# Three reorderings behind attention in a one-core decoder layer

## The edit

ScalarE issues the root of group 2 between the two heads' copies of `z_t` in the step (GROUPS, 1) and no longer ahead of both. TensorE computes `unit(0, 3)` between `token_ranks(2, ...)` and the wait for `rank_taken`, and no longer behind convolution 5; VectorE takes its product in the matching place. In the tail the additions of sums are dealt out anew over the shared chunks, and the addition (2, 1) goes behind `shared_add`; the stores of the groups are issued in the order 0, 3, 1, 2.

```diff
@@ stores, SyncE
-            for j in (0, 1, 3, 2):
+            for j in (0, 3, 1, 2):
                 if j < GROUPS - 1:
                     sp.wait_ge(comb_done, comb_at(SUMS - 1, j))
@@ behind attention, TensorE
             conv(3, 5)
             pe.wait_ge(y_taken, FILTERS * last + 4)
             token_ranks(2, banks[1])
+            unit(0, 3)
             pe.wait_ge(rank_taken, 3)
             conv(5, 6)
-            unit(0, 3)
             conv(6, 9)
             unit(0, 4)
@@ attention step, ScalarE
                     for i in range(4):
                         h = i % 2
-                        if i == 2 and p == 1 and g == GROUPS:
+                        if i == 3 and p == 1 and g == GROUPS:
                             root((g - 2) * GB, (g - 1) * GB)
@@ behind attention, VectorE
             route_place(2, banks[1])
+            shared_mult(0, 3)
             conv(5, 6)
-            shared_mult(0, 3)
             conv(6, 9)
@@ tail, VectorE
-                for nth, j in {1: ((0, 3), (0, 0)), 2: ((0, 1), (0, 2)), 3: ((1, 3), (1, 0), (1, 1)),
-                               4: ((1, 2), (2, 3), (2, 0)), 5: ((2, 1),)}.get(i, ()):
+                for nth, j in {1: ((0, 3), (0, 0)), 2: ((0, 1), (0, 2), (1, 3)), 3: ((1, 0), (1, 1), (1, 2)),
+                               4: ((2, 3),), 5: ((2, 0),)}.get(i, ()):
                     combine(nth, j)
             dve.wait_ge(comb_done, comb_at(SUMS - 1, GROUPS - 1))
             shared_add(GROUPS - 1)
+            combine(SUMS - 1, 1)
             combine(SUMS - 1, 2)
```

## What the kernel has to compute

```python
x = x + attention(layernorm(x))            # 16 heads of 128, rotary, causal softmax, W_O

# second part, v = layernorm(x), x1 = x2 = ctx, 16 filters, 8 x 8 ranks
kv  = vr[:, :, :, None, :] * x2r[:, :, None, :, :]
y   = irfft(rfft(kv, n=fft) * k_f, n=fft)[..., :L] + kv * skip
x   = x + einsum('bhijl,bhil->bhjl', y, x1r)

# third part, h = layernorm(x)
probs = softmax(h @ gate_w.T);  topk_w, topk_idx = top_k(probs, 4)
topk_w = topk_w / topk_w.sum(-1)
shared = silu_mul(h @ shared_gate_up.T) @ shared_down.T * sigmoid(h @ shared_gate_vec.T)
sparse = sum over e of (silu_mul(h @ w_gu[e].T) @ w_d[e].T) * combine[:, e]
x = x + shared + sparse
```

## The kernel as it stood

| what | value |
| --- | --- |
| time, median of 3 | 970.07 us |
| profiled execution, its own time | 968.15 us |
| its span | 966.3 us, 18710 instructions |
| busy: TensorE (PE), VectorE (DVE), ScalarE (ACT), GpSimd (POOL) | 935.6, 761.1, 392.9, 407.4 us |
| chain that ended last | PE 89%, DVE 6%, DMA 2%, issue 1%, ACT 1% |
| granted clock: 642 to 650, 650 to 654, 654 to 662 us | 1.00, 0.57, 1.00 |
| granted clock: 712 to 720, 720 to 730, 730 to 740 us | 1.00, 0.66, 1.00 |
| PE busy from 780 to 940 us (the slots) | 159.39 of 160 us |
| DVE, last addition of sums (L1832) | 961.99 to 963.21 us |

### Profiler output for the unedited kernel

One profiled execution on the slowest core, in us unless ns is written; L12 is line 12 of the kernel. 1 busy time (PEld: TensorE's weight loads), 2 busy tenths in 40 slices (PEclk: granted clock), 3 DMA queues, 4 the chain that ended last, 5 costly groups with the idle time before them and its releaser, 6 DMA issues.

```text
span 966.3 us, 18710 instructions
## 1 busy us (share of the span) xinstructions
PE 935.6 (97%) x6081; PEld 830.0 (86%) x6081; DVE 761.1 (79%) x1692; ACT 392.9 (41%) x1153; POOL 407.4 (42%) x320
## 2 busy tenths in 40 slices
PE   6999999999999999999999999988999999999997
PEld 6788888988888888898888888876887799999985
DVE  6878967877877888777788976677677988888867
ACT  3546444443323444233364332352245444444430
POOL 1312313154412125465213546404725267777760
PEclk9999999999999999999999999999999999999998
DMA  7963297421078932205967450225151277878769
GB/s 272 314 238 144 104 353 281 185 89 65 1 247 301 373 132 89 77 35 184 329 229 281 156 178 23 98 91 213 57 208 65 60 124 131 130 129 133 127 108 321
DMA packets 64846, 161.22 MB, mean 167 GB/s; under 512 B 6640, under 2 KB 40304, under 8 KB 63600
## 3 DMA queue, kind: packets, MB, share of 16 engines
q1 hardware_dynamic: 50304, 140.97, 41.2%
q0 software_dynamic: 14448, 19.05, 12.2%
HBM read 84.72 MB, written 75.27 MB: 166 GB/s over the span
## 4 chain that ended last, share of the span: by engine, by line
PE 89%; DVE 6%; DMA 2%; issue 1%; ACT 1%; SPq 1%; POOL 0%; DVEq 0%; POOLq 0%
PE bank L499 12%; PE bank L729 11%; PE bank L501 11%; PE bank L500 11%; PE bank L747 7%; PE bank L579 6%; PE bank L880 4%; PE bank L565 3%; PE bank L602 3%; PE bank L604 3%; PE bank L603 3%; PE bank L838 2%; PE bank L848 2%; PE bank L548 2%; PE bank L550 2%; PE bank L549 2%
## 5 line engine op out<-in xcount | busy, mean ns | idle before, releaser
L1238 POOL TENSOR_TENSOR rot<-turn 128x512 f32<-128x512 f32 x64 | 93.3, 1458 | 282.7 <-DVE rtotal L1395 216.6
L1406 DVE SCALAR_TENSOR_TENSOR turn<-bank,bqk,trig 128x1024 f32<-128x1024 f32 x128 | 162.2, 1280 | 29.0 <-PE bank L501 25.9
L1301 POOL DMA_INDIRECT sums<-ysb,token_at x79 | 123.0, 1557 | 61.9 <-DMA sums<-ysb,token_at 26.2
L1268 POOL TENSOR_TENSOR kv<-c_t,v_t 128x512 f32<-128x512 f32 x64 | 67.6, 1069 | 132.4 <-PE bank L604 68.9
L729 PE MATMUL bank<-wo,z_t 128*128 128x256 f32 x512 | 115.9, 379 | 0.8 <-ACT z_t L1087 0.8
L499 PE MATMUL bank<-xt_hi,w_hi 128*128 128x512 f32 x256 | 105.4, 412 | 1.7 <-DVE xt_lo L1370 1.7
L729 PEld LDWEIGHTS bank<-wo,z_t 128*128 128x128 f32 x512 | 94.9, 190 | 12.7 <-ACT z_t L1087 1.0
L1079 ACT COPY prob_t<-bank 128x512 f32<-128x512 f32 x64 | 37.5, 586 | 164.5 <-PE bank L565 164.5
L501 PE MATMUL bank<-xt_hi,w_lo 128*128 128x512 f32 x256 | 100.1, 391 | 0.0
L1045 ACT ACTIVATE prob<-prob,negmax 128x128 f32<-128x128 f32 x256 | 99.0, 390 | 2.5 <-DVE negmax L1391 2.4
L1056 ACT COPY v<-bank 128x512 f32<-128x512 f32 x64 | 37.6, 587 | 153.4 <-PE bank L501 153.4
(11 more groups left out here) (191 smaller groups left out, 2328.5 us busy)
## 6 DMA issues: line engine op xcount, KB each, us to landing
xs<-zeros SPq DMA_DIRECT2D x16, 2120.0 KB, 13.6
w_hi<-w_dram SPq DMA_DIRECT2D x24, 768.0 KB, 4.3
w_lo<-w_dram SPq DMA_DIRECT2D x24, 768.0 KB, 7.3
xe_all<-xs SPq DMA_DIRECT2D x79, 132.5 KB
sums<-zeros SPq DMA_DIRECT2D x3, 2176.0 KB, 18.2
raw<-in_wqkv SPq DMA_DIRECT2D x16, 384.0 KB, 4.4
w_dram<-w_hi SPq DMA_DIRECT2D x8, 768.0 KB, 6.6
w_dram<-w_lo SPq DMA_DIRECT2D x8, 768.0 KB, 8.2
```

The lines of the kernel that those rows point to most:

```text
L1238: nc.gpsimd.tensor_tensor(rot[m][1][:], turn[m][1], turn[m][2], ALU.add).then_inc(rot_pool, 1)
L1268: nc.gpsimd.tensor_tensor(kv[f % 4][:], c_t[:, :, ch].unsqueeze(3).to_broadcast(wide), v_t[:, :, ch].unsqueeze(2).to_broadcast(wide), ALU. ...
L1301: nc.gpsimd.indirect_dma_start(sums_dram[s % SUMS], bass.IndirectOffsetOnAxis(ap=token_at[:, s:s + 1], axis=0), ysb[s % YBUFS][:], None, c ...
L1406: last = nc.vector.scalar_tensor_tensor(turn_all[m][:, 2 * i:2 * i + 2, :], qk_bank[2 * m + i][:].unsqueeze(1).to_broadcast([128, 2, GT]), ...
```

## Forecast, written ahead of the run

Behind attention TensorE was taken to set the time, with short waits on chains through other engines. 970.1 + 0.85 (root) - 1.9 (unit) + 0.2 (tail) = 969.2 us, range 967.3 to 971.0 us.

## Timing with the edit

Run time stayed within half a per cent, down by 0.28%.

The changed kernel takes 966.4 us (median of 13 runs, 962.8 to 967.1), the kernel before 969.5 us in the same comparison (13 runs, 966.6 to 971.0). The ratio is 0.9972, with a 95% interval of 0.9961 to 0.9982: 2.7 us faster, between 1.7 and 3.8 us.

The account below looks back on a forecast made before the run.

Parts of the forecast that it names:

- The unit: TensorE's 2.78 us wait for the ranks: the shared unit fills it, convolution 12 then waits for Pool; 1.9 us gained.
- The root: Behind attention: the root comes about 0.85 us later and TensorE's transposes of the normalised tokens wait for it; 0.85 us lost.
- The forecast's fear: Behind the root's gap or at 720 us: half speed grows 3 us, costing 1.5 us, Pool takes back more; 971.5 us.
- The tail: Kernel's end: last shared product starts 1.07 us earlier, VectorE stays busy, stores crowd a little more; 0.2 us lost.

## Afterwards

### Why the prediction was wrong

**What made the kernel faster.** The shared unit, moved into TensorE's wait for the ranks of group 2, is the main cause. With this part alone the kernel took 965.3 us against 967.0 us, ratio 0.9973 (0.9960 to 0.9987), as much as the whole change (0.9972 in one comparison, 0.9981 in another). From the last group's convolution 0 to its convolution 12 the stage takes 38.35 us in the mean of six traces that have the wait and 35.52 us in five that don't. Part of this is work put into idle time, 1.8 us, and the rest is TensorE's clock, to which the forecast gave no term. That clock is the step that failed.

**The unit: right in mechanism, too small in size.** The forecast took 2.78 us of filled wait, gave back about 0.8 us because GpSimd's products for convolutions 12 to 15 come no earlier, and counted 1.9 us (its own rows, 699.29 less 697.3, give 2.0). That is what traces with an equal clock show: 37.27 us down to 35.5 us, 1.8 us, with a new wait of 0.98 us for GpSimd at convolution 12. Its products start 34.2 us behind convolution 0 in the first trace before and 34.3 us in the trace after, so they did come no earlier. What failed is the silent assumption that the wait costs only its own length. In four of the six traces with the wait (two of three of the unchanged kernel) TensorE got half clock for 3.4 us right behind it, mostly on the shared unit's matmuls, and the stage took 38.9 us, 1.6 us more. In none of the five traces with the unit in the wait was the clock below full there. In the mean the term is 2.8 us, not 1.9. The one trace that the forecast rested on was one of the two without this stretch. The Trainium skill, page "TensorE: Matmul & The Clock Gate", in its section on HAM oscillation, tells of matmuls that start slow because TensorE waited for data before them. Four of these six traces agree, with a mean clock of 0.57 from 676 to 680 us in one of the unchanged kernel against 1.00 with the unit moved, and two don't.

The timed runs say the same. In 61 runs of kernels with the unit in the wait the mean clock is 0.9920, in 111 runs without it 0.9902 (standard errors 0.0003 and 0.0002). In the unchanged kernel a run takes about 0.63 us less for each 0.001 of mean clock (969.3 us at 0.988, 966.2 us at 0.993), so this is worth about 1.1 us, an estimate. At equal clock, by the same price, the unit alone gains 1.9 us, the number of the forecast, and the whole change 0.7 us; the rest of the whole's 1.8 us in that comparison is clock. The wait brings the stretch often and not always, and what decides it in one execution is not shown.

**The root: right wait, cost too small.** ScalarE's root (the start of the inverse square root that normalises group 2's tokens) went behind the first head's copy. The forecast said that it comes 0.85 us later there and all of TensorE with it (its own rows, 638.50 and 0.67 less 638.25, give 0.92). Measured against the start of the first head's product it starts 1.80 us behind and not 0.80, and the transposes come 1.0 us later (11.05 us behind the attention product of the step before, against 10.05 us), with a wait of 2.60 us. At equal clock the moved root alone costs 1.5 us (969.1 us against 967.0 us, ratio 1.0020, 1.0006 to 1.0034, mean clock the same), and where traces have one stretch at half clock between 638 and 656 us the stage up to convolution 0 takes 31.0 to 31.2 us with it and 30.0 us without. So it costs 1.0 to 1.5 us. The mean over all traces hides this, 30.84 against 31.11 us: with the root at its old place five of six had two such stretches, with the moved root each of five had one. The timed runs don't bear out that the moved root saves a stretch (mean clock 0.9903 against 0.9902), and the two traces with the root alone moved are of executions with mean clocks of 0.994 and 0.993, which only three of the twelve timed runs reach.

The forecast's fear that the longer gap would lengthen the half clock did not come true. With the gap filled by eleven matmuls one stretch was left, later and behind no gap, and the kernel took 966.7 us, against 966.5 us for the changed kernel in the same comparison.

**The tail: right.** The forecast said that the last shared product starts about 1 us earlier, and that this brings nothing, since VectorE has as many additions behind it, plus 0.2 us for crowded stores. The last addition ends 26.4 us behind the last slot's down product both before and with the tail alone. From that addition to the end it is 3.4 us and not 3.1. With the tail alone the kernel took 968.8 us against 967.0 us, ratio 1.0006 (0.9992 to 1.0021): no gain. The cost is 0.2 us at equal clock and 0.4 us in the means of the traces, both within their scatter.

**The sum and the range.** The forecast summed +0.85, -1.9 and +0.2 us to 0.9 us gained; the traces give +0.3, -2.8 and +0.4, with +0.2 in the slots, 2.0 us gained; the timed runs give 2.7 us (1.7 to 3.8) and, in a second comparison, 1.8 us (0.4 to 3.3). From 970.1 us a gain of 2.0 us would have been 968.1 us and one of 2.7 us 967.4 us, both inside the range. The time fell below it only because the start was too high as well: 970.1 us came from three runs that agreed within 0.9 us. The same kernel then had medians of 969.5, 967.0, 967.5 and 968.4 us in four comparisons, and single runs from 965.3 to 972.1 us. A range of 3.7 us around one such median was too narrow.

**What isn't explained.** The parts timed by themselves sum to nothing (0.27% faster, 0.20% and 0.06% slower), while the whole is 0.2 to 0.3% faster. Some of that is clock: the twelve runs with the tail alone had a mean clock of 0.9888 against 0.9902, worth 0.8 us by that price, and no trace shows a reason for it in the tail. At equal clock the parts sum to about 0.2 us gained and the whole gains 0.7 us, each uncertain by about 0.5 us. The unchanged kernel against itself came out at 0.9995 (0.9981 to 1.0008), so differences of 0.1% can't be told from none here.

### What to carry to other kernels

A wait of TensorE of some 3 us can cost more than its length: look at the clock in the slices behind it, in more than one trace, before the wait is priced. Work that is ready anyway belongs into such a wait, and the next wait behind it (here 0.98 us for GpSimd) says how much of the gain stays. Bringing a copy forward at the price of another operation pays only if TensorE's next work hangs on the copy; here it hung on the root. Where two kernels differ by 0.3% or less, compare their runs at equal clock, too: that turned 2.4 us for the unit into 1.9 us, and 1.1 us for the tail into 0.2 us.

### What the runs showed of the hardware

One and the same code doesn't get the same clock in every execution. Three traces of the unchanged kernel have 10.2, 13.6 and 13.6 us at half clock between 630 and 740 us. Two more stretches, at 346 and 510 us, where no kernel here differs, are in six of eleven traces, one of the three of the unchanged kernel among them. There the attention product of step (GROUPS, 0) starts at 631.8 to 632.5 us, and at 629.7 to 629.9 us in the others: about 2.3 us that a comparison of two single traces would put down to the change. The Trainium skill, page "TensorE: Matmul & The Clock Gate", Part 1, calls the number of slow matmuls at a kernel's start variable from run to run; here slow stretches vary so 346 us and more into the kernel.

Half clock also came without a stop of TensorE ahead of it. With the wait for the root filled, TensorE was busy for 6.00 of the 6 us before 650 us, 2.8 us of them, from 646.9 us, on 24 products of 18 columns, and half clock was granted from 649.9 us.

A half-clock stretch costs what falls into it: 1.6 us on the shared unit's matmuls behind the wait for the ranks (38.9 against 37.3 us), 1.0 us for the second one between 638 and 656 us (31.0 against 30.0 us), and about 1.1 us for each of those at 346 and 510 us.
